# A mixture-of-experts kernel on one core: TensorE's start-up code moved into the loop over expert units

### What is the reference?

```python
def cond(x, indices, fc1_w, fc1_b, fc2_w, fc2_b, experts_w, experts_b):
    h = gelu(einsum('bnd,hd->bnh', x, fc1_w) + fc1_b, approximate=False)
    shared = einsum('bnh,sh->bns', h, fc2_w) + fc2_b
    expert_x = einsum('bnh,bph->bnp', h, experts_w[indices]) + experts_b[indices][:, None, :]
    return concatenate([shared, expert_x], axis=-1)          # (2, 1024, 256)

def ffn(x, Wg, W1, b1, W2, b2):                              # 2048 tokens, 8 experts, top 2
    S = sigmoid(xt @ Wg)
    G, I = top_k(S, 2)
    h = gelu(einsum('nd,edf->enf', xt, W1) + b1[:, None, :]) # F = 1024
    y = einsum('enf,efd->end', h, W2) + b2[:, None, :]
    combine = zeros((N, E)).at[arange(N)[:, None], I].add(G)
    return einsum('ne,end->nd', combine, y)

x = x + ffn(cond(x, itok, ...), ...)                         # float32
```

### What does the change do?

What TensorE does between the table and the loop becomes a function, `start_up`, and is called inside the loop over units, in a branch behind the body for three tiles. An outer loop runs twice: in its first pass the inner loop runs once, with a made-up word that says three tiles, and so comes to `start_up`; there the true number of units and the word of unit 0 are read, and the second pass goes over the units. The body for three tiles stands behind one more test (`real > 0`). The idle products ahead of the table are 8 rounds of 8 instead of 18 of 8.

```diff
--- before.py
+++ after.py
@@ -226,10 +226,13 @@
         class Units:
 
 
-            def __init__(self, eng, name):
+            def __init__(self, eng, name, word=None):
                 self.eng = eng
                 self.held = eng.alloc_register(name)
-                self.fetch(0)
+                if word is None:
+                    self.fetch(0)
+                else:
+                    eng.reg_mov(self.held, word)
 
             def fetch(self, i):
                 word = self.eng.value_load(word_i[0:1, bass.ds(i, 1)], min_val=0, max_val=8 * NEXT_E_AT - 1)
@@ -618,7 +621,6 @@
                     route_places(NV - 2)
             route_places(NV - 1)
             pe.wait_ge(gelu_done, C * NV)
-            keep_clock(18)
 
 
             def unit_first(v, c, e, n_rows):
@@ -708,30 +710,43 @@
                     mm = second(c, n_tiles - 1)
                 mm.then_inc(last_done, 1 + JW - n_tiles)
 
-            pe.wait_ge(table_ready, 1)
+            units_of = Units(pe, "pe_word", JW * T_AT)
+            rounds = pe.alloc_register("rounds")
+            pe.reg_mov(rounds, 1)
+
+            def start_up():
+
+
+                keep_clock(8)
+                pe.wait_ge(table_ready, 1)
+                pe.reg_mov(rounds, unit_count(pe) - 1)
+                units_of.fetch(0)
+                first_tiles = units_of.take().tiles
+                keep_clock(4)
+                pe.wait_ge(w_ready[0], 2)
+                turn_x(NV, JW)
+                idle_products(24)
+                for c in range(BACK):
+                    open_unit(0, c, 0, first_tiles)
+                    idle_products(8, 1)
+                pe.wait_ge(y_evac, NV)
+
+            with pe.Fori(0, 2) as real:
+                with pe.Fori(0, pe.snap(rounds, min_val=1, max_val=MAXU - 1)) as i:
+                    this = units_of.take()
+                    n_tiles, next_tiles, e, e_next = this.tiles, this.next_tiles, this.expert, this.next_expert
+                    with pe.If(n_tiles < 3):
+                        with pe.If(n_tiles > 1):
+                            expert_unit(i, e, e_next, next_tiles, 2)
+                        with pe.Else():
+                            expert_unit(i, e, e_next, next_tiles, 1)
+                    with pe.Else():
+                        with pe.If(real > 0):
+                            expert_unit(i, e, e_next, next_tiles, 3)
+                        with pe.Else():
+                            start_up()
+
             units = unit_count(pe)
-            units_of = Units(pe, "pe_word")
-            first_tiles = units_of.take().tiles
-            keep_clock(4)
-            pe.wait_ge(w_ready[0], 2)
-            turn_x(NV, JW)
-            idle_products(24)
-            for c in range(BACK):
-                open_unit(0, c, 0, first_tiles)
-                idle_products(8, 1)
-            pe.wait_ge(y_evac, NV)
-
-            with pe.Fori(0, units - 1) as i:
-                this = units_of.take()
-                n_tiles, next_tiles, e, e_next = this.tiles, this.next_tiles, this.expert, this.next_expert
-                with pe.If(n_tiles < 3):
-                    with pe.If(n_tiles > 1):
-                        expert_unit(i, e, e_next, next_tiles, 2)
-                    with pe.Else():
-                        expert_unit(i, e, e_next, next_tiles, 1)
-                with pe.Else():
-                    expert_unit(i, e, e_next, next_tiles, 3)
-
             last_tiles = units_of.take().tiles
             with pe.If(last_tiles > 2):
                 last_unit(units - 1, 3)
```

### What did one profiled run look like?

How to read it: one execution, slowest core, us unless ns; L and a number is a source line. 1 busy time by engine, 2 the same in 40 slices (tenths; PEclk the granted TensorE clock), 3 DMA queues, 4 the chain that set the end, 5 groups by cost and what they waited for, 6 DMA issues and landing times.

```text
span 406.1 us, 11420 instructions
## 1 busy us (share of the span) xinstructions
PE 364.2 (90%) x2995; PEld 357.4 (88%) x2996; DVE 227.6 (56%) x630; ACT 243.9 (60%) x524; POOL 119.6 (29%) x108
## 2 busy tenths in 40 slices
PE   7899899999987786499999699999999999999950
PEld 6899899999987785499999699999999999999940
DVE  3444855565657455346677755557645544666530
ACT  4745556656631075467789776788776667687500
POOL 2250742223335100041131542113433113305251
PEclk9989989999998999599999999999999999999995
DMA  7964114121112585832648673236632232303042
GB/s 234 416 272 129 30 55 157 55 77 54 55 55 98 171 240 176 290 67 52 169 118 239 153 191 64 55 53 179 145 66 53 53 58 34 66 0 39 1 53 26
DMA packets 33353, 45.66 MB, mean 112 GB/s; under 512 B 2762, under 2 KB 29714, under 8 KB 33170
## 3 DMA queue, kind: packets, MB, share of 16 engines
q1 hardware_dynamic: 25072, 35.28, 26.8%
q0 software_dynamic: 7584, 9.85, 15.0%
q10 hardware_dynamic: 674, 0.24, 0.4%
HBM read 31.87 MB, written 15.59 MB: 117 GB/s over the span
## 4 chain that ended last, share of the span: by engine, by line
PE 75%; DMA 7%; issue 5%; SPq 3%; DVE 3%; ACT 2%; POOL 1%; ACTq 1%; POOLq 0%; DVEq 0%
PE hps L634 23%; PE yps L642 22%; PE yps L471 12%; PE hps L460 10%; PE xps L480 3%; DMA raw<-in_L_ffn_W 3%; DMA cbias<-in_L_cond_experts_b 2%; PE yps L585 1%; PE hps L585 1%; ACT g L871 1%; DMA expert_rows<-fill 1%; PE rL L526 1%; DMA out_rows<-ysb,yidx 1%; POOL out_rows L443 1%; SPq L323 1%
## 5 line engine op out<-in xcount | busy, mean ns | idle before, releaser
L932 DVE TENSOR_TENSOR hT<-g,hT 128x256 fp32r<-128x256 f32 (+1 forms) x200 | 91.4, 460 | 103.3 <-ACT hT L874 67.9
L634 PE MATMUL hps<-xT,w1s 128*128 (+1 forms) x816 | 134.8, 301 | 15.5 <-issue 7.7
L634 PEld LDWEIGHTS hps<-xT,w1s 128*128 128x128 f32 x816 | 115.4, 190 | 18.7 <-issue 17.0
L642 PE MATMUL yps<-w2s,hT 128*128 (+1 forms) x888 | 128.3, 283 | 0.5 <-DVE hT L932 0.5
L428 POOL DMA_INDIRECT out_rows<-ysb,yidx x39 | 64.7, 1658 | 189.6 <-DVE yidx L1177 182.6
L642 PEld LDWEIGHTS yps<-w2s,hT 128*128 128x128 f32 x888 | 116.7, 190 | 0.7 <-DVE hT L932 0.7
L871 ACT ACTIVATE g<-hps,biasT 128x256 f32<-128x256 f32 (+1 forms) x136 | 68.4, 503 | 54.5 <-PE hps L634 51.0
L874 ACT ACTIVATE hT<-g 128x256 fp32r<-128x256 f32 (+1 forms) x136 | 61.1, 450 | 4.3
L471 PE MATMUL yps<-fc2T,hT 128*128 (+1 forms) x384 | 58.4, 294 | 1.3 <-DVE rows L955 1.3
L460 PE MATMUL hps<-xT,fc1T 128*128 128x256 f32 x384 | 56.7, 287 | 0.1
L471 PEld LDWEIGHTS yps<-fc2T,hT 128*128 128x128 f32 x384 | 51.6, 194 | 1.8 <-issue 1.7
(11 more groups left out here) (135 smaller groups left out, 247.2 us busy)
## 6 DMA issues: line engine op xcount, KB each, us to landing
raw<-in_L_ffn_W SPq DMA_DIRECT2D x16, 1024.0 KB, 5.9
xu<-expert_rows SPq DMA_DIRECT2D x17, 397.5 KB, 3.2
expert_rows<-fill SPq DMA_DIRECT2D x8, 397.5 KB, 5.2
xu<-in_x SPq DMA_DIRECT2D x8, 256.0 KB, 2.8
raw<-in_L_cond_fc_w SPq DMA_DIRECT2D x3, 512.0 KB, 6.1
b2bc<-in_L_ffn_b SPq DMA_DIRECT2D x1, 1024.0 KB, 12.4
out_rows<-ysb,yidx POOLq DMA_INDIRECT x39, 3.9
raw<-in_L_cond_fc_w SPq DMA_DIRECT2D x2, 256.0 KB, 7.0
```

What stands on the lines that cost most here:

```text
L634: mm = nc.tensor.matmul(hps[:, c % 2, 0:n_rows], w1s[:, a, k, c * P:(c + 1) * P], xT[:, bass.ds(v % 2, 1), b, k, 0:n_rows], start=(n == 0) ...
L642: mm = nc.tensor.matmul(yps[:, j, 0:D], hT[:, a, c, j * P:(j + 1) * P], w2s[:, bass.ds(slot, 1), b, c, :], start=(c == 0 and n == 0), stop ...
L932: nc.vector.tensor_tensor(hT[:, 1, c, 0:n_rows], g[:, c, 0:n_rows], hT[:, 0, c, 0:n_rows].bitcast(F32), ALU.subtract).then_inc(hsplit_done, 1)
```

### How long did it take before?

| | |
|---|---|
| median of 3 runs | 409.36 us (407.52 to 409.83) |
| profiled execution | 407.79 us, span 406.1 us |
| PE busy | 364.2 us (90%) |
| ACT busy | 243.9 us (60%) |
| DVE busy | 227.6 us (56%) |
| POOL busy | 119.6 us (29%) |
| mean granted TensorE clock | 0.963 of full speed |
| queue q8, kind instruction | 12 packets, 0.20 MB |
| queue q14, kind instruction | 11 packets, 0.09 MB |
| chain that ended last | PE 75%, DMA 7%, issue 5%, SPq 3%, DVE 3% |

### Did it help?

The edit hardly moved the run time (+0.46%).

The kernel takes 409.62 us (median of 20 runs, 407.73 to 412.33) where the kernel before takes 407.89 us (20 runs beside them). The ratio, estimated from the runs, is 1.0046, 95% interval 1.0025 to 1.0067: 1.9 us slower (1.0 to 2.7), clear of the noise; the two medians by themselves are 1.7 us apart. The profiled execution took 409.08 us, its span 407.4 us.

The account below looks back on a forecast made before the run. TensorE was taken to bound the kernel over the expert units (90% busy), but not right behind the moved work, where it waits for a chain through ScalarE and weights. Sum: 409.4 - 1.7 = 407.7 us, range 404.8 to 411.3.

Parts of the forecast that it names:

- The gain: Behind unit 0, TensorE resumes 2.24 us after the GELU it needs; about 2 us is code loading, 1.7 us comes off.
- the jump to the start-up's new place: TensorE jumps over the bodies to the start-up and back, reading the loop's end before unit 0; no cost in the sum.
- a late start passes through to the end: Transposes of unit 0's rows at 140.73 us let SyncE load unit 1, fill five tails, then load the weights.
- The case for slower: At the start-up and unit 0: transposes and weights come 2 us later, 411.5 us; slower by over 0.5% had chance 0.20.
- the two causes: Cold code at the one-tile body at 147 us with full DMA engines, or 64 idle products instead of 144 leaving the clock low.
- Fewer idle products: Ahead of the table, only 64 idle products instead of 144 leave the clock low; transposes and weights come 2 us later.
- cold code at the one-tile body: The jump into that body finds cold code at 147 us while DMA engines are full; transposes and weights 2 us later.

### Why was the prediction wrong?

The prediction was 407.7 us, faster by 1.7 us; measured were 409.62 us beside 407.89 us, slower by 1.9 us. The change won the 2 us that it was made for, and lost more ahead of them: at the far branch to the start-up TensorE waited 10.38 us for code, and the transposes of unit 0's rows came 5.1 us later behind the router's last products than before (2.75 and 2.37 us, below). The time foretold was worked out from a base of 409.4 us, the median of three runs; 20 runs gave 407.89 us. So it is no merit of the sum that the measured time lies inside its range.

**The gain came, in the size foretold.** It was said that TensorE's return behind unit 0 waits some 2 us longer than the GELU that releases it, for code, and that reading the loop's code ahead of unit 0 takes most of that away (1.7 us). TensorE returned 2.24 us behind that GELU before and 0.18 us after, and a code block was loaded in the stretch from 161 to 165 us before and none after. The Trainium skill's page "Runtime: NRT & Kernel Launch", section "Instruction fetch mechanics", says: "A taken branch whose target isn't in the current 2-page window forces a DMA fetch of the target page before execution can continue — an ifetch stall." The trace agrees with the stall, by the 2.24 us and the block above. It doesn't agree with a window of two pages for TensorE: three blocks were loaded on the way over the bodies to the start-up, and from 151 us to 391 us none was, though units of two, of three and again of two tiles followed each other; the measurement decides. The page also puts a block at 16 KiB, and the trace agrees: 12 blocks in 0.20 MB on queue q8.

**The step that failed: the jump to the start-up's new place stood in the sum at nothing.** The prediction said that the start-up costs little where it was, since it waits there for the table (ready at 136.3 us) and for unit 0's rows (140.7 us), and it named the jump to the new place only for what it would win behind unit 0. The runs showed two terms in its place.

The first is what stands behind the jump. The start-up lies behind all three bodies, and TensorE stood still for 10.38 us (125.46 to 135.84 us) until its code was there. In the same stretch VectorE finished the table, at 134.8 us, so the eight rounds of idle products (eight products on ones each) that were to bridge the wait for it only began when it was over. Until 139.9 us they ran at the lower clock, to which TensorE had fallen. These windows of the changed kernel (us, then busy time of PE, PEld, DVE, ACT and POOL, granted clock, DMA share, GB/s) show it:

```profile
127.00:132.00 5.00, 0.00 (x0) 0.00 (x0) 4.48 (x25) 0.00 (x0) 3.83 (x4) 0.50 0.77 237
132.00:137.00 5.00, 1.16 (x12) 1.19 (x13) 2.59 (x9) 0.00 (x0) 1.00 (x1) 0.50 0.54 173
137.00:142.00 5.00, 4.50 (x55) 4.33 (x53) 0.00 (x0) 0.00 (x0) 0.00 (x0) 0.71 0.31 89
```

No product runs in the first window, and the granted clock of 0.50 is the 1.2 GHz level. The eight rounds end at 141.50 us, after 5.66 us. The rows had landed by 142.07 us, when VectorE copies out their gates, but the transposes started at 144.33 us: 5.45 us behind the issue of the load, against 3.08 us before, so 2.37 us late. This is what turned the change into a loss, and it is shown. With one round instead of eight, and all else as in the changed kernel, the transposes came 3.14 us behind the load, and the kernel took 407.48 us, a ratio of 0.9996 (0.9959 to 1.0032) to the kernel before: no loss, and no gain. It is not the number of the rounds: with eight rounds instead of eighteen in the kernel before, the time did not change (0.9997, 0.9963 to 1.0031). Nor is it the loop nest: with the start-up's branch ahead of the bodies, TensorE stood still for 0.50 us there.

The second is the load of unit 0's rows itself. It was issued 13.70 us behind the router's last products instead of 10.95 us, though the last scatter was issued equally late in both (6.87 and 6.88 us behind them). This term is the larger one in the profiles, and it is there with one round too. Both kernels with the start-up behind the bodies have it so (13.70 and 13.65 us). The kernel before has 10.95 us, and so, nearly, have three others: with eight more rounds ahead of the transposes 11.58 us, with eight rounds instead of eighteen 11.33 us, with the start-up's branch in front of the bodies 11.28 us. The queues of the changed kernel, from 130.5 to 131 us (code) and from 137 to 138 us (scatter), packets, MB, share of 16 engines:

```profile
q8 instruction: 2, 0.03, 65.2%
```

```profile
q0 software_dynamic: 7, 0.02, 6.3%
```

Two code blocks took 5.2 us of DMA engine time between them (65.2% of 16 times 0.5 us), 5.1 us in the kernel with one round, where a block at 169 to 175 us in the kernel before took 1.15 us (1.2% of 16 times 6 us). Some packets of the scatter still ran beyond 137 us, 11.8 us behind the router's last products; before, none ran later than 10.3 us behind them. That the blocks hold the scatter back is the likely reading, carried by when they run and by the terms of the six kernels; a kernel that takes the far branch only after the scatter was not tried, so this is argued and not shown.

**That a late start passes through to the end was right.** The prediction had the transposes as the head of the chain over unit 1's load, the fills and the weights. With the code in its old place and the transposes held back by eight more rounds, 3.7 us, the kernel became 2.9 us slower (1.6 to 4.2); the stall behind unit 0 absorbs none to speak of, since it follows the weights. The case for slower that the prediction named had the right place and the right chain: transposes and weights 2 us late. Neither of the two causes that it gave is the one found. Fewer idle products changed nothing, as above; it was the late ones. And cold code at the one-tile body cost nothing more than before: TensorE stood still ahead of it for 0.36 us, 0.82 us before. That the size of 2 us is near the 2.37 us is luck. Its 411.5 us is the base plus 2 us (411.4) with nothing of the gain taken off.

**The sum, as measured:** +2.75 us (load issued late), +2.37 us (idle products in the way), -0.91 us (a somewhat shorter way from the transposes to the weights, not explained), -2.05 us (no wait for code behind unit 0), together +2.16 us in the profiles and 1.9 us (1.0 to 2.7) in the times. Beside it stands +0.65 us at 232 us, where the first six products behind a wait of 1.5 to 1.9 us ran at the lower clock in all three kernels with the start-up in the loop (1.65, 1.65 and 1.59 us) and in none of the other three (1.00, 1.00 and 0.98 us); its cause is open, and with it the two single profiles come to +2.81 us, a little more than the times bear out.

### What carries over to other kernels?

Code that TensorE reached for the first time by a far branch cost a wait of its own here, and moving the code moved this wait rather than removing it: look in the trace for the instruction queue's packets and for an "issue" gap behind the branch, and place the first reading where the engine has nothing to do and, if the argument about the scatter holds, where no transfer that others wait for is under way. Work that only fills a wait (idle products for the clock) has to be counted again when something else fills it: here seven rounds too many cost 2.4 us, and without them the change breaks even. Ask of every wait what its end releases: nothing needed TensorE during most of its 10.3 us of standing still, but 2.4 us ahead of the transposes moved everything behind them.

### What did the runs show of the hardware?

The wait for code went with the distance of the branch: with the start-up behind three bodies TensorE waited 10.38 us, and queue q8 moved three blocks from 126 to 131 us; with it in front, TensorE waited 0.50 us there and no block moved. That fits the blocks in between being loaded on the way; no run separates them from the target's own. Single blocks took 0.9 to 1.8 us of DMA engine time, and a full load of transfers alone doesn't lengthen them: the one of 161 to 165 us in the kernel before ran beside the weights (DMA share 1.12, as the packets' times add up) and took 1.02 us (1.6% of 16 times 4 us). The two that began together near 131 us, beside the scatter and the fills, took 5.2 us between them. Once the bodies had been read, no block was loaded from 175 us to near the end at 390 us, over the rest of the 17 units, in the kernel before as in the changed one. And a stall of 7.5 us or of 4.8 us brought TensorE to the lower clock alike: the first six products behind either took 1.64 us.
